# Splitting VectorE's reciprocal-deviation chain around an h_lo subtraction in a state-space and feed-forward kernel

### What is the reference?

```
y_mod = _ln(y) * (1 + scale_a[:, None]) + shift_a[:, None]
a_y = _s5(y_mod, ...)              # B product, complex scan over time, C product, + D*u
y = y + gate_a[:, None] * a_y
y_norm = _ln(y) * (1 + scale_c[:, None]) + shift_c[:, None]
y_mod = y_norm * (1 + scale_ff[:, None]) + shift_ff[:, None]
h = jax.nn.gelu(y_mod @ W1 + b1)   # 512 -> 2048
ff_y = h @ W2 + b2                 # 2048 -> 512
return y + gate_ff[:, None] * ff_y
```

### Which lines change?

The function `rsqrt` already takes a first and a last operation. Operations 0 to 3 stay in step 9; operations 4 to 8 go to step 10, behind `h_lo(10)`.

```
                 if step == NORM_SECOND_AT:
                     residual(HTILES + 1)
                     second_moments()
-                    rsqrt(slice(2 * TILES + HTILES, 3 * TILES))
+                    rsqrt(slice(2 * TILES + HTILES, 3 * TILES), 0, 4)
                 if step == NORM_SECOND_AT + 1:
+                    rsqrt(slice(2 * TILES + HTILES, 3 * TILES), 4)
                     second_normalize()
```

### What did one profiled run look like?

One profiled execution on the slowest core, in us unless ns is written; L12 is line 12 of the kernel. 1 busy time (PEld: TensorE's weight loads), 2 busy tenths in 40 slices (PEclk: granted clock), 3 DMA queues, 4 the chain that ended last, 5 costly groups with the idle time before them and its releaser, 6 DMA issues.

```text
span 146.0 us, 2412 instructions; the slowest of 8 cores (145.4 to 146.0 us)
## 1 busy us (share of the span) xinstructions
PE 137.3 (94%) x858; PEld 114.1 (78%) x858; DVE 97.9 (67%) x263; ACT 74.0 (51%) x161; POOL 44.1 (30%) x77
## 2 busy tenths in 40 slices
PE   2996899999998999999999999999999999999991
PEld 2994543688326999899889798899899889989980
DVE  2869898989786699999998933834222118355391
ACT  4296707979506987688725536632332324423400
POOL 3370492400074594553333340000000049400000
PEclk9999999999999999999999999999999999999999
DMA  5899999999999998994009200000000720002104
GB/s 118 222 292 298 332 336 349 334 332 319 297 399 330 317 336 239 287 263 127 0 13 195 83 0 0 0 4 0 0 0 1 56 20 2 0 0 108 40 0 144
DMA packets 6540, 22.61 MB, mean 155 GB/s; under 512 B 768, under 2 KB 2304, under 8 KB 4736
## 3 DMA queue, kind: packets, MB, share of 16 engines
q1 hardware_dynamic: 6384, 22.32, 51.1%
q10 hardware_dynamic: 144, 0.13, 0.3%
HBM read 21.40 MB, written 1.05 MB: 154 GB/s over the span
## 4 chain that ended last, share of the span: by engine, by line
PE 83%; DVE 7%; DMA 4%; ACT 2%; issue 1%; SPq 1%; ACTq 0%; DVEq 0%
PE bank L768 10%; PE bank L574 10%; PE bank L575 10%; PE bank L576 10%; PE bank L769 10%; PE bank L777 10%; PE bank L593 5%; PE bank L603 5%; DMA prefix<-h_prefix 4%; PE bank L646 3%; PE bank L718 2%; PE bank L613 1%; DVE newton L1047 1%; PE bank L683 1%; PE bank L583 1%
## 5 line engine op out<-in xcount | busy, mean ns | idle before, releaser
L1035 DVE TENSOR_TENSOR h_lo<-bank,h_hi 128x256 fp32r<-128x256 f32 x30 | 12.6, 422 | 31.4 <-ACT h_hi L854 31.3
L768 PE MATMUL bank<-u_hi,w_hi 128*128 128x256 f32 x128 | 32.3, 285 | 0.9 <-ACT u_hi L860 0.6
L769 PE MATMUL bank<-u_hi,w_lo 128*128 128x256 f32 x128 | 32.0, 283 | 0.0
L470 POOL TENSOR_TENSOR w_lo<-w_raw,w_hi 128x512 fp32r<-128x512 f32 x16 | 21.9, 1377 | 33.2 <-ACT w_hi L854 33.2
L768 PEld LDWEIGHTS bank<-u_hi,w_hi 128*128 128x128 f32 x128 | 24.3, 190 | 3.1 <-DVE h_lo L1035 1.0
L769 PEld LDWEIGHTS bank<-u_hi,w_lo 128*128 128x128 f32 x128 | 24.4, 191 | 1.0
L854 ACT ACTIVATE h_hi<-bank 128x256 fp32r<-128x256 f32 x30 | 11.5, 383 | 26.8 <-PE bank L576 26.5
L574 PE MATMUL bank<-w_hi,h_hi 128*128 128x512 f32 x60 | 23.7, 395 | 0.0
L575 PE MATMUL bank<-w_lo,h_hi 128*128 128x512 f32 x60 | 23.7, 395 | 0.0
L576 PE MATMUL bank<-w_hi,h_lo 128*128 128x512 f32 x60 | 23.3, 389 | 0.0
L989 ACT ACTIVATE bank<-bank,small 128x256 f32<-128x256 f32 x32 | 14.3, 446 | 17.2 <-PE bank L777 17.1
(11 more groups left out here) (190 smaller groups left out, 201.2 us busy)
## 6 DMA issues: line engine op xcount, KB each, us to landing
mod_w<-h_mod SPq DMA_DIRECT2D x7, 1024.0 KB, 19.7
w_raw<-h_w SPq DMA_DIRECT2D x7, 1024.0 KB, 17.1
prefix<-h_prefix SPq DMA_DIRECT2D x4, 256.0 KB, 4.7
x<-h_x SPq DMA_DIRECT2D x4, 256.0 KB, 11.2
w_raw<-h_w SPq DMA_DIRECT2D x1, 768.0 KB, 28.7
out_y<-x SPq DMA_DIRECT2D x3, 256.0 KB, 2.1
b_raw<-h_b SPq DMA_DIRECT2D x1, 512.0 KB, 10.6
c_nat<-h_c SPq DMA_DIRECT2D x1, 512.0 KB, 17.4
```

The source lines that it names most:

```text
L470: return nc.gpsimd.tensor_tensor(o, a, b, ALU.subtract)
L768: nc.tensor.matmul(hidden(step), w1_hi[g][:, k, part], u_hi[:, k, tokens(step)], start=(j == 0), stop=False)
L769: nc.tensor.matmul(hidden(step), w1_lo[g][:, k, part], u_hi[:, k, tokens(step)], start=False, stop=False)
L1035: return nc.vector.tensor_tensor(o, a, b, op)
```

### What were the times without the change?

| what | before |
|---|---|
| median of 3 runs | 147.6 us (147.37 to 147.78) |
| the profiled execution | 147.76 us |
| its span, slowest core (core 3) | 146.0 us |
| the spans of the 8 cores | 145.4 to 146.0 us |
| busy: PE, DVE, ACT, POOL | 137.3, 97.9, 74.0, 44.1 us |
| granted TensorE clock | 1.000 on every core |

### What was expected?

TensorE, busy 137.3 of 146.0 us, was taken as the bound, with one wait for VectorE. Removing that wait gave -0.54 us and all other terms 0: 147.60 - 0.54 = 147.06 us, range 146.75 to 147.5.

### What happened to the run time?

The edit hardly moved the run time (-0.38%).

| what | before | after |
|---|---|---|
| median, 22 runs each | 147.55 us | 147.08 us |
| ratio of the runs, with its 95% interval | | 0.9962 (0.9951 to 0.9972) |
| span of the profiled execution, slowest core | 146.0 us (core 3) | 145.2 us (core 7) |
| spans of the 8 cores | 145.4 to 146.0 us | 144.0 to 145.2 us |

The change makes the kernel 0.38% faster, 0.56 us by the ratio and 0.47 us by the medians. Two of the 22 runs of the changed kernel had a low clock on two of their cores and took 163.67 and 164.32 us; the ratio leaves them out.

The account below looks back on a forecast made before the run.

Parts of the forecast that it names:

- The stall: TensorE's first L768 of step 12 waits for `h_lo(10)`; 3.36 us against 2.82, so 0.54 us to gain.
- step (1): `h_lo(10)` on VectorE moves behind n = 3, ends about 80.3 instead of 82.41, and TensorE's wait goes: -0.54 us.
- step (2): Rest of VectorE's chain: GpSimd's subtraction still holds up one operation, normalizations start at 82.37 instead of 82.33; 0 us.
- steps (3) and (4): `turn_y(2)` keeps 1.75 us or more of cover, and `h_lo(11)`, queued behind the normalizations, 1.7 us; 0 us each.
- rival D: Slower, about 148.2 us: a late `h_hi(10)` from ScalarE would delay operations 4 to 8 and the normalizations; chance 0.05.
- step (5): Behind step 12 no matmul waits for anything, so the 0.54 us should arrive whole at the end.
- B: Smaller gain, 147.35 us: TensorE reaches ScalarE's work earlier, gelu of step 12 may move less, half lost again; chance 0.10.
- Rival C: No effect, 147.6 us: runs without a profile lack the stall because GpSimd begins at another moment; chance 0.07.

Follow-up runs that it names:

- hlo_last: Kernel before with `h_lo(10)` moved behind both normalizations, at full clock; ratio 1.0057, 148.43 against 147.59 us.
- psum_chain: Kernel before, order untouched, with the variance tile v, second input of operation n = 7, in a PSUM bank; ratio 1.0006 at the low clock.
- dummy8: Changed kernel with eight extra 128x256 multiplications between the chain and the normalizations, results unused; ratio 1.0186 at the low clock.
- pool_late: Kernel before with GpSimd's W1 subtraction of block 14 waiting for both normalizations; four low-clock runs, ratios 1.0000, 0.9992, 0.9999, 0.9993.
- split7: Changed kernel with operations 0 to 6 ahead of `h_lo(10)`, 7 and 8 behind; low-clock ratios 0.9997, 1.0005, 0.9995.
- split8: Changed kernel with operations 0 to 7 ahead of `h_lo(10)`, only 8 behind; low-clock ratios 0.9999 and 1.0000.

### Why the prediction came out as it did

The time forecast was 147.06 us, 0.54 less; measured were 147.08 us and 0.56 less by the ratio.

- *The stall, 0.54 us.* Right in cause and size: step 12 fell from 3.36 to 2.81 us. hlo_last moved the same wait the other way and found 0.92 us for 0.91. Reading the stall from the spacing of like matmuls gave the size; the 0.27 us at the row would have given half.
- *`h_lo(10)`, step (1).* Forecast start 79.9, end 80.3 on core 3's clock of before. Taking GpSimd's start as the mark (80.45 before, 80.61 after), it started at 79.89 and ended at 80.31. Right.
- *The rest of the chain, step (2).* This step chose the wrong branch. I took n = 5 as the operation caught, and the normalizations at 82.37. It was n = 6, and they came at 82.19 by the same mark. The branch stood in the text at 82.17, with the rule of the Trainium skill behind it (SBUF — State Buffer, "Who interferes with whom"), and n = 5, issued 0.03 us ahead of GpSimd, passed as that rule has it. It cost nothing, since the cover was 2 us. psum_chain confirms the rule's condition on this kernel: one of two inputs moved to PSUM, and the 1.24 us became 0.16.
- *The cover, steps (3) and (4).* Right: no new wait. After the change the first normalized tile is there at about 82.9 and the transposes start at 85.02, a cover of 2.2 us (forecast: 1.75 or more). dummy8 used up all of its cover, 2.69 us at the low clock. My sentence that each further microsecond costs TensorE one held in dummy8 on five cores (1.99 us for 1.95) and was too low on the other three (3.27 for 1.95), which set the time. At the low clock, rival D's price would have been too small by that; at the full clock hlo_last, whose wait was shorter, shows no such addition.
- *What follows, step (5).* Right: 53.08 us from step 12 to the last L777 before and after. In B, ScalarE's gelu of step 12 did lose its idle time (it starts at 83.83, directly behind the second `w_hi`), but nothing waited for it, and B did not happen.
- *Rival C* asked whether the unprofiled runs have the stall. At the full clock they do, since their ratio shows the gain. But it holds something that I had not seen: at a granted clock of 0.836 pool_late and the two splits, which have no wait in their rows, are as long as the kernel before, and at that clock psum_chain, with VectorE's order of before, has no wait in its rows either. So at that clock it is as C had it: GpSimd begins at another moment, the chain is through, and there is nothing to gain.

What stays open: whether taking the hold away without the change gives the whole 0.56 us at the full clock (pool_late), and whether cuts after n = 6 and n = 7 give 0.54 and 0.2 to 0.3 us there. That is argued from psum_chain's cores 4 and 5, not shown. The changed kernel itself was not compared with the kernel before at the low clock either. In the changed kernel TensorE's matmuls wait for nothing in the 32 steps, so no version of this place can gain more.

### What carries over to other kernels?

When a chain of tiny dependent operations is late, look for the one that is long, and for what runs beside it on GpSimd: here 1.1 of the chain's 2.8 us were one operation waiting for a GpSimd subtraction to end. If the operation can't be kept out of GpSimd's way, take out from behind it whatever the bounding engine wants next; an operation with one input in PSUM passes. And price a stall from the spacing of like instructions on the waiting engine, on every core, and at the clock at which the kernel will run.

### What did the runs show of the hardware that was not expected?

- A wait of 1.95 us on TensorE (dummy8), out of a granted clock of 0.81, was followed on three of the eight cores by over 3 us with the clock down to 0.50, and there cost 1.3 us more than itself; on the other five it cost itself alone. The wait of 1.19 us in hlo_last, out of the full clock, had no such sequel on any core: step 13 took its usual 3.70 us.
- A lower granted clock changes whether and which operation is held up, not only how long the matmuls take: GpSimd's subtraction moved by 0.36 us against VectorE's chain, from 0.07 us ahead of n = 7 to 0.29 us behind it.
- Of the five chips on which the experiments ran, four granted 0.836 of the clock on nearly all cores, and one the full clock on nearly all. At the low clock split7 and split8, which also take `h_lo(10)` forward, gained nothing (ratios 0.9995 to 1.0005).
